# Key sums of attention with an add on GpSimd, and first queries moved from two queues

### Which function is being tuned?

```python
def _L0_attn_ref(x_bld, Wq, Wkv_down, Wk_up, Wv_up, Wout):
    q_blhd = jnp.einsum('bld,dhk->blhk', x_bld, Wq)
    latent_bll = jnp.einsum('bld,dc->blc', x_bld, Wkv_down)
    k_blhd = jnp.einsum('blc,chk->blhk', latent_bll, Wk_up)
    v_blhd = jnp.einsum('blc,chk->blhk', latent_bll, Wv_up)
    attn = jnp.einsum('bqhd,bkhd->bhqk', q_blhd, k_blhd) / jnp.sqrt(jnp.asarray(HD, dtype=x_bld.dtype))
    attn = jax.nn.softmax(jnp.where(mask, attn, neg_inf), axis=-1)
    y_blhd = jnp.einsum('bhqk,bkhd->bqhd', attn, v_blhd)
    return jnp.einsum('bqhd,hdo->bqo', y_blhd, Wout)
h = _layernorm(x, axis=-1) * (1 + ca) + sa
x = x + ga * _L0_attn_ref(h, ...)
...
```

### What does the change do?

In values, the sum over keys for the late queries was two matmuls with ones, one over block 1 and one over block 2. GpSimd now adds blocks 1 and 2 into a new tile, both, after each pair's select, and one matmul with ones takes the sum; the early queries keep theirs. The matmuls with ones wait for both_done, the ones with the latents stand ahead of that wait. In the way in, the copies of the first half of the first sequence's queries are issued half by SyncE and half by ScalarE, and the second sequence's queries and token latents are made beside pairs 2, 4 and 5 where they were beside 1, 2 and 2.

```diff
+        both = sb("both", [P, 4, 2, P])
...
-                    for off, kb in ((0, 0), (0, 1), (SEQ, 0), (SEQ, 1)):
+                    for kb in range(2):
                         for q in range(4):
-                            k = q % 2
-
-                            weights = prob[:, (2 * g + q // 2) % 4, :].rearrange("p (b k q) -> p b k q", b=3, k=2)
-                            first = off + kb * P
-                            last = nc.tensor.matmul(
-                                psC[LD * q:LD * (q + 1), first:off + SEQ],
-                                lat_tok[:, par, kb, :] if off == 0 else ones[:],
-                                weights[:, 0:2, k, :] if kb == 0 else weights[:, 2, k, :],
-                                start=(off == 0 and kb == 0), stop=(off == SEQ and kb == 1))
+                            k, slot = q % 2, (2 * g + q // 2) % 4
+                            weights = prob[:, slot, :].rearrange("p (b k q) -> p b k q", b=3, k=2)
+                            nc.tensor.matmul(psC[LD * q:LD * (q + 1), kb * P:SEQ], lat_tok[:, par, kb, :],
+                                             weights[:, 0:2, k, :] if kb == 0 else weights[:, 2, k, :],
+                                             start=(kb == 0), stop=False)
+                    pe.wait_ge(both_done, n * PAIRS + (2 * g + 2))
+                    for half in range(2):
+                        for q in range(4):
+                            k, slot = q % 2, (2 * g + q // 2) % 4
+                            weights = prob[:, slot, :].rearrange("p (b k q) -> p b k q", b=3, k=2)
+                            last = nc.tensor.matmul(psC[LD * q:LD * (q + 1), SEQ + half * P:SEQ + half * P + P], ones[:],
+                                                    weights[:, 0, k, :] if half == 0 else both[:, slot, k, :],
+                                                    start=False, stop=(half == 1))
                     last.then_inc(pv_done, 1)
...
-                    if p in (1, 2):
-                        query(1, 1, p - 1)
-                    if p == 2:
+                    if p in (2, 4):
+                        query(1, 1, p // 2 - 1)
+                    if p == 5:
                         latent_tokens(1, 1)
...
-                        move_queries(t, t, half)
+                        move_queries(t, t, half, parts=(0, 1) if t == half == 0 else range(4))
...
+                def move_other_heads():
+                    act.wait_ge(q_lo, 1)
+                    for q in (2, 3):
+                        src = slice(LD * q, LD * (q + 1))
+                        for r, part in enumerate((Qh, Qh, Ql)):
+                            act.dma_start(Q[LD * r:LD * (r + 1), 0, q:8:4, :].bitcast(F32),
+                                          part[src, 0, :, :].bitcast(F32)).then_inc(q_moved[0], 16)
...
                         query_hi(n, half, first=(n == 0))
+                        if n == half == 0:
+                            move_other_heads()
...
+                    parts = prob[:, p % 4, :].rearrange("p (b k q) -> p b k q", b=3, k=2)
+                    pool.wait_ge(causal_done, n * PAIRS + (p + 1))
+                    nc.gpsimd.tensor_tensor(both[:, p % 4, :, :], parts[:, 1, :, :], parts[:, 2, :, :], ALU.add
+                                            ).then_inc(both_done, 1)
...
-                    if p in (1, 2):
-                        query_lo(1, p - 1)
-                    if p == 2:
+                    if p in (2, 4):
+                        query_lo(1, p // 2 - 1)
+                    if p == 5:
                         latent_copy(1, 1)
```

More of the change, by code:

```diff
@@ L253, in attention @@
                  "lat_done", "lat_hi", "lat_lo", "lt_done", "lt_copied", "q_done", "q_hi", "q_lo", "s_done", "near_done", "max_done", "mh_done",
-                 "mhl_done", "mt_done", "nm_done", "st_done", "exp_done", "causal_done", "pv_done", "lden_done", "rden_done",
+                 "mhl_done", "mt_done", "nm_done", "st_done", "exp_done", "causal_done", "both_done", "pv_done", "lden_done", "rden_done",
                  "ctx_done", "y_done", "x_done"]
         (mean_done, xc_done, sq_done, var_done, lnv_done, rstd_done, xn_done, h_done, lat_done, lat_hi, lat_lo, lt_done, lt_copied,
-         q_done, q_hi, q_lo, s_done, near_done, max_done, mh_done, mhl_done, mt_done, nm_done, st_done, exp_done, causal_done, pv_done,
+         q_done, q_hi, q_lo, s_done, near_done, max_done, mh_done, mhl_done, mt_done, nm_done, st_done, exp_done, causal_done, both_done, pv_done,
          lden_done, rden_done, ctx_done, y_done, x_done) = [ctx.enter_context(nc.semaphore("a_" + n)) for n in names]
@@ L443, in _, with move_queries @@
             def _(sp):
-                def move_queries(t, par, half):
+                def move_queries(t, par, half, parts=range(4)):
                     sp.wait_ge(q_lo, t * 2 + (half + 1))
-                    for q in range(4):
+                    for q in parts:
                         src = slice(LD * q, LD * (q + 1))
```

### Where does the old version spend its time?

The page is one execution under the profiler, slowest core; times in us unless marked ns, Lnnn a source line. Parts: engine busy times, 40 slices in busy tenths (PEclk is TensorE's granted clock), DMA queues, the critical chain, the costliest instruction groups (busy, mean ns, idle before and its releaser), DMA issues. The chain is left out here.

```text
span 2042.4 us, 35046 instructions
## 1 busy us (share of the span) xinstructions
PE 1708.1 (84%) x10299; PEld 1059.0 (52%) x10299; DVE 1444.6 (71%) x2813; ACT 1284.9 (63%) x2150; POOL 747.2 (37%) x863
## 2 busy tenths in 40 slices
PE   5799999999999996666729999668888888888777
PEld 4566667666666663444517777533333333333232
DVE  3466666666666652777747777429999999999688
ACT  2255555555555554566627777247877878778688
POOL 0022222222222222455636777424444444444222
PEclk8799999999999997888759999769999999999799
DMA  7232332332333224011153333410000000000001
GB/s 224 64 77 70 76 76 69 77 75 72 74 74 77 70 61 43 30 37 38 41 96 91 94 95 93 134 62 1 1 1 0 1 1 1 0 0 1 0 36 46
DMA packets 124348, 111.17 MB, mean 54 GB/s; under 512 B 26224, under 2 KB 116400, under 8 KB 123568
## 3 DMA queue, kind: packets, MB, share of 16 engines
q1 hardware_dynamic: 110560, 88.04, 17.5%
q0 software_dynamic: 9216, 19.02, 2.9%
q10 hardware_dynamic: 4496, 3.36, 0.8%
HBM read 31.51 MB, written 28.51 MB: 29 GB/s over the span
## 5 line engine op out<-in xcount | busy, mean ns | idle before, releaser
L556 POOL TENSOR_SCALAR_AFFINE_SELECT prob<-prob 128x512 f32<-128x512 f32 x256 | 163.1, 637 | 605.7 <-ACT prob L504 605.7
L2117 DVE TENSOR_TENSOR_SCAN K_s<-A_s,psD_s 128x514 f32<-128x514 f32 x262 | 317.3, 1216 | 26.0 <-ACT A_s L1945 23.3
L504 ACT ACTIVATE prob<-psT 128x768 f32<-128x768 f32 x256 | 207.6, 811 | 177.4 <-PE psT L343 173.8
L1825 PE MATMUL psY_s<-M_s,diag 128*128 128x512 f32 x520 | 285.0, 631 | 39.7 <-POOL M_s L2048 39.7
L597 DVE TENSOR_REDUCE mx<-psS 128x2 f32<-128x256 f32 x256 | 108.7, 425 | 191.6 <-PE psS L328 189.2
L1811 PE MATMUL psC_s<-Ch,sel_s 128*128 128x512 f32 x262 | 176.9, 676 | 37.2 <-DVE M_s L2125 33.6
L1338 POOL DMA_INDIRECT rows_out<-yr_b,slot_b x160 | 161.7, 1011 | 87.1 <-issue 51.0
L1945 ACT ACTIVATE A_s<-dtx,negA 128x512 f32<-128x512 f32 x264 | 183.0, 713 | 0.2
L600 DVE TENSOR_REDUCE mx<-psS 128x2 f32<-128x512 f32 x256 | 174.2, 680 | 0.0
L1086 POOL DMA_INDIRECT rows_in<-HT_m,idx_m x128 | 129.3, 1010 | 119.3 <-DVE HT_m L1192 83.3
L2125 DVE TENSOR_TENSOR M_s<-K_s,psC_s 128x512 f32<-128x512 f32 x229 | 151.6, 662 | 6.7 <-PE psC_s L1811 6.7
(11 more groups left out here) (389 smaller groups left out, 4363.0 us busy)
## 6 DMA issues: line engine op xcount, KB each, us to landing
Q<-Qh SPq DMA_DIRECT2D x512, 64.0 KB, 2.0
Q<-Ql SPq DMA_DIRECT2D x256, 64.0 KB, 2.0
rows_b<-rows_in SPq DMA_DIRECT2D x44, 260.0 KB, 2.8
M_s<-rows_out SPq DMA_DIRECT2D x8, 512.0 KB, 4.5
tp<-rows_out SPq DMA_DIRECT2D x8, 512.0 KB, 4.4
out<-X SPq DMA_DIRECT2D x16, 256.0 KB, 2.0
X<-in_x SPq DMA_DIRECT2D x1, 3584.0 KB, 16.4
rows_out<-yr_b,slot_b POOLq DMA_INDIRECT x160, 2.4
```

The costliest lines, as they stand in the source:

```text
L504: nc.scalar.activation(prob[:, p % 4, :], psT[:, 0:768], ACT.Exp).then_inc(exp_done, 1)
L556: nc.gpsimd.affine_select(out=near, in_=near, compare_op=ALU.is_ge, fill=zero, base=0, pattern=[[0, 2], [0, 2], [1, P]], channel_multiplier=-1
L1825: nc.tensor.matmul(psY[:, par, :], diag[:, k, :], M[:, k % 4, :], start=(k == 0), stop=(k == NST - 1)).then_inc(acc_done, 1)
L2117: nc.vector.tensor_tensor_scan(K[:, k % 4, :, :].rearrange("p s t -> p (s t)"), A[:, k % ADEEP, :, :].rearrange("p s t -> p (s t)"), steps ...
```

### How fast was the old version?

| what | before |
|---|---|
| device time, median of 3 (lowest to highest) | 2036.49 us (2036.08 to 2037.17) |
| the profiled execution's own time | 2044.12 us |
| span of the profile | 2042.4 us |
| granted TensorE clock, mean of the span | 0.928 |
| TensorE / VectorE / ScalarE / GpSimd busy, 200 to 400 us | 196.39 / 126.49 / 115.38 / 45.89 us |
| granted clock, 48 to 64 us | 0.61 |
| granted clock, 200 to 400 us | 1.00 |

### What did the forecast say?

The prediction took TensorE to set the pace in attention's steady state. From 2036.5 us it took 27 for key sums, added 6 for add waits and took 2 for the way in: 2013.5 us, range 2004 to 2026 us.

### What happened to the run time?

The edit saved 0.81% of the run time.

| what | before | after |
|---|---|---|
| device time, median of 4 executions (lowest to highest) | 2036.28 us (2035.70 to 2037.17) | 2020.03 us (2015.67 to 2022.55) |
| ratio, 95% interval | | 0.9919 (0.9907 to 0.9932) |
| span of the profile | 2042.4 us | 2020.5 us |
| first scores by key to the last residual of attention | 77.84 to 789.36 = 711.5 us | 73.76 to 770.33 = 696.6 us |
| attention's loop, per sequence | 22.20 us | 21.77 us (21.48 to 22.12) |

The kernel is faster by 0.8%. The time per sequence is the mean of 29 periods, from the 2nd to the 31st transpose of the maxima (psM<-ident,mhl): (740.28 - 96.44)/29 before, (722.17 - 90.95)/29 after. Before, the periods agree within 0.03 us from the third on; after, they scatter by 0.6 us.

The account below looks back on a forecast made before the run.

Parts of the forecast that it names:

- Shorter key sums save 0.21 us in each of 128 groups: TensorE in attention: each head's key sum loses 128 of 384 columns, saving 0.21 us per four-head group, 27 us in all.
- The add takes 0.65 to 0.75 us, is just in time, and costs 6 us: GpSimd's 128x256 add ends just before the key sums start; a 0.1 us wait in about half the groups was allowed.
- VectorE and ScalarE have idle time and shift along: Attention's steady state: both engines idle before the work TensorE releases, so they follow its earlier pace; no separate size.
- The way in gives 2 us, the two queues nothing: Ahead of attention's loop: spreading queries and latents between pairs gives about 2 us; issuing first queries from two queues counts nothing.
- The strongest way to a slower kernel, an add of 1.1 us: GpSimd's add, slowed beside VectorE, holds every key sum about 0.35 us, ending near 2052 us; chance of slower 0.07.

### Why was the prediction right in direction and size, and which step failed?

The forecast was 2013 us with a range of 2004 to 2026 us; measured were 2020.03 us, 16.3 us less than before, where 23 us less was forecast.

- **Shorter key sums save 0.21 us in each of 128 groups (two pairs of heads each), 27 us.** Right for the group, but not all of it reached the loop. From the value sums to the next scores a group takes 1.22 us, where it took 1.44 us. This saving is the main cause of the measured 16.3 us: with the changed way in (the stretch ahead of attention's loop) alone and the old key sums the kernel took 2036.23 us, a ratio of 1.0006 (0.9994 to 1.0018).
- **The add takes 0.65 to 0.75 us, is just in time, and costs 6 us.** It takes 0.73 us. Without it, with the second key block left out of the sums, attention's loop takes 21.65 us per sequence instead of 21.77 us (21.60 instead of 21.76 us without the first period), 4 to 5 us in 30 sequences. The term was nearly right in size.
- **VectorE and ScalarE have idle time and shift along.** This is the step that failed. It looked at the engines alone and not at the DMA chain that joins two sequences. TensorE's scores by key of a sequence wait for its maxima. TensorE transposes them, a DMA from ScalarE's queue writes them to DRAM, and another reads them back into Q. Before, TensorE had enough work of its own for that time: the scores start 5.34 us after the transpose in a steady 22.20 us loop. With shorter key sums the loop should fall by 4 x 0.212 = 0.85 us per sequence; it fell by 0.43 us. The range held this cost, although the sum had no term for it.
- **The main cause of the missing gain** is that the read of the maxima became the last wait, and that the write ahead of it grew. The SyncE queue takes 7.6 us, as before, to issue the twelve copies of the queries' first half, while the transpose comes earlier, so the last copy now runs into the write, which takes 1.80 us instead of 1.48 us. The read leaves that much later, overlaps the copies of the second half for longer (0.73 us instead of 0.27 us), and its data take 1.09 us instead of 0.93 us. With 2 of the 24 copies per sequence left out (the last two of the first half) the write was back at 1.48 us, the scores started 5.15 us after the transpose instead of 5.51 us, a sequence took 21.45 us instead of 21.77 us, and the kernel 2010.45 us. With all copies kept, but the read not waiting for the write (each sequence takes the first one's maxima), a sequence took 21.51 us and the kernel 2009.95 us. With 2 copies fewer in the kernel before, nothing changed (2034.28 us, ratio 1.0002). So of 0.85 us per sequence 0.43 us came through, 0.31 us (21.766 - 21.453) went into the trip through DRAM and 0.12 to 0.16 us into the add. In 30 sequences that is 9.4 us and 4 to 5 us; 2036.3 - 27 + 9.4 + 4 = 2022.7 us, by the measured terms, beside 2020.03 us measured. How the trip's share divides between the longer write and the longer read stays open.
- The Trainium skill, page "DMA: Bandwidth & Descriptors", section "Issuing engines are not separate DMA queues", says that DMAs started by different engines run on the same 16 DMA engines and interleave. The runs agree: a write from ScalarE's queue took 1.80 us where its packets met those of a copy from SyncE's queue, and 1.48 us where the copy's last packet had ended before.
- **The way in gives 2 us, the two queues nothing.** The two queues gave nothing, for the reason named: ScalarE issued until 40.48 us, and its next cast of queries started at 40.52 us, where it was at 37.53 us. The spreading did bring pairs 2 and 3 from 5.43 us to 2.85 us apart. But the time of the way in alone shows no gain, and more than 1.2 us (0.06% of the time) is outside its interval. The loop began 4.1 us earlier in the profile (77.84 to 73.76 us), yet with the old way in and two copies fewer it began at 73.90 us too, so most of that belongs to the one profile. Whether a gain of 1 us is there stays open. The stages behind attention, the same in all these kernels, took 1253.0 us in the profile of before and 1244.0 us in that of the kernel before with two copies fewer, more than what is looked for.
- The strongest way to a slower kernel, an add of 1.1 us, did not come: 0.73 us.

### What carries over to other kernels?

When TensorE bounds a loop, look for the longest chain that crosses from one pass to the next, DMA trips included, and ask how much of TensorE's work covers it; here the 0.21 us that TensorE saved at that place turned into a wait. A queue whose issue time is fixed does not move along with faster engines, so work whose issue was clear of another transfer's by 0.3 us can run into it. Leaving out a few transfers shows that they cost time; cutting the one wait shows by which way they do. Where part of a change falls ahead of long stages that vary by several us, a profile that shows it starting earlier is no gain until it is timed alone.

### What did the runs show of the hardware that was not expected?

- A 32 KB write to DRAM took 1.48 us, from the third sequence on, when the other queue's last 64 KB copy had been issued 0.9 us earlier, and 1.76 to 1.84 us when that copy's issue ended within about 0.1 us of the write's start. The write's own packets took 0.30 us in both; the delay is ahead of the first of them (1.06 us after the issue instead of 0.81 us).
- TensorE's start at the seam was steady within 0.06 us when TensorE's own work set it, and scattered from 5.21 to 5.87 us when the read did. That also shows in the whole: the periods of the loop went from a spread of 0.03 us to one of 0.6 us.
- GpSimd's add of 128x256 takes 0.73 us and that of 128x512 1.27 us, so half the elements cost more than half the time. Twice the work on GpSimd (322.94 us busy between 100 and 740 us, where it was 147.17 us) slowed neither of VectorE's maxima: 425 ns and 681 ns each after, 425 ns and 680 ns before.
